# The order of the expert choice, the state's decay and the first norm inside one step of a state-space layer

## The diff under test

Three orders change; no operation is added or taken away. On VectorE the nine places of the choice are spread between the nine taps of the first half of the convolution; when there is no convolution any more, they run in one piece at the head of the step. On GpSimd the decay of the state comes first in a step. On ScalarE the first norm (x1) is applied behind the silu of z.

```diff
@@ gpsimd
             def step(t, par):
+                c, p = t - 2, par
+                if on(c):
+
+                    wait(pool, q_s, c - 1)
+                    pool.tensor_tensor(sdec[p], state[p], heads(cd_all, c), ALU.mult).then_inc(q_sd, 1)
                 c, p = t - 1, 1 - par
                 if on(c):
...
-                c, p = t - 2, par
-                if on(c):
-
-                    wait(pool, q_s, c - 1)
-                    pool.tensor_tensor(sdec[p], state[p], heads(cd_all, c), ALU.mult).then_inc(q_sd, 1)
@@ scalar
-                for c in at_step(x1_steps(), t):
-
-                    wait(act, q_rstd, 4 * (group_of(c) + 1))
-                    act.activation(u_res[:, c % RING, :], u_res[:, c % RING, :], ACT.Identity, bias=shift[:, c:c + 1],
-                                   scale=rstd[:, c:c + 1]).then_inc(q_x1, 1)
...
                     act.activation(zs[p], bank[2][:, :], ACT.Silu).then_inc(q_silz, 1)
+                for c in at_step(x1_steps(), t):
+
+                    wait(act, q_rstd, 4 * (group_of(c) + 1))
+                    act.activation(u_res[:, c % RING, :], u_res[:, c % RING, :], ACT.Identity, bias=shift[:, c:c + 1],
+                                   scale=rstd[:, c:c + 1]).then_inc(q_x1, 1)
@@ vector
+                def pick_step(i):
+
+                    if i == 0:
+                        pick_max()
+                    elif i == 1:
+                        pick_gap()
+                    elif i == 2:
+                        pick_first()
+                    elif i == 3:
+                        pick_lowest()
+                    elif i == 4:
+                        pick_onehot()
+                    else:
+                        count_before(i - PICK)
+
                 def taps(c, p, n):
 
                     wait(dve, q_tap, 2 * c + n + 1)
                     for k in range(HALO):
                         for m in range(BANK_TILES * n, BANK_TILES * (n + 1)):
+                            if n == 0:
+                                pick_step(BANK_TILES * k + m)
                             if k:
...
                 if on(t):
                     taps(t, par, 0)
-                pick_max()
+                else:
+                    for i in range(PICK + GMAX):
+                        pick_step(i)
...
-                pick_gap()
-                if on(c):
...
-                pick_first()
                 if on(t):
                     taps(t, par, 1)
-                pick_lowest()
...
-                pick_onehot()
...
-                count_before(0)
...
-                count_before(1)
...
-                count_before(2)
...
-                count_before(3)
```

## The program it belongs to

```python
zxbcdt = u @ in_proj_w
...
conv = sum((xp[:, i:i + L, :] * cw[i] for i in range(D_CONV))) + conv_bias
xBC = conv * jax.nn.sigmoid(conv)
...
y, _ = _ssd(x * dt[..., None], A[None, None, :] * dt, Bm, Cm, CHUNK)
y = y + D_param[None, None, :, None] * x
y = y.reshape(b, L, D_INNER)
y = y * (z * jax.nn.sigmoid(z))
y = y * jax.lax.rsqrt(jnp.mean(jnp.square(y), axis=-1, keepdims=True) + EPS) * norm_weight
return y @ out_proj_w
...
router_logits = x @ Wr
router_probs = jax.nn.softmax(router_logits, axis=-1)
expert_idx = jnp.argmax(router_probs, axis=-1)
p_max = jnp.max(router_probs, axis=-1, keepdims=True)
...
x = _layernorm(x + _L0_attn_ref(x, ...), axis=-1)
x = _layernorm(x + _L0_ffn_ref(x, ...), axis=-1)
```

## Where the time went without the edit

| what | value |
|---|---|
| time, median of 3 runs | 780.83 us (779.16 to 782.97) |
| the profiled execution | 779.71 us, its span 777.9 us |
| mean granted TensorE clock in it | 0.953 |
| TensorE busy | 693.7 us (89%) |
| VectorE busy | 548.8 us (71%) |
| GpSimd busy | 469.9 us (60%) |
| ScalarE busy | 451.0 us (58%) |
| taps of the convolution on VectorE, L1157 | 576 times, 341 ns each |
| mask products on GpSimd, L513 | 64 times, 1893 ns each |
| one operation of the choice, L1097 | 11 times, shortest 168, median 864, longest 5714 ns |
| state-space pipeline | about 40 to 465 us of the span |

### Profiler output for the unedited kernel

One profiled execution on the slowest core, in us unless ns is written; L12 is line 12 of the kernel. 1 busy time (PEld: TensorE's weight loads), 2 busy tenths in 40 slices (PEclk: granted clock), 3 DMA queues, 4 the chain that ended last, 5 costly groups with the idle time before them and its releaser, 6 DMA issues. The chain is left out here.

```text
span 777.9 us, 15012 instructions
## 1 busy us (share of the span) xinstructions
PE 693.7 (89%) x4956; PEld 571.1 (73%) x4956; DVE 548.8 (71%) x1480; ACT 451.0 (58%) x1092; POOL 469.9 (60%) x470
## 2 busy tenths in 40 slices
PE   6678999997999979979999833999999999999992
PEld 5555777675777757757776633999999999999992
DVE  2669999999999998999999952344444444454441
ACT  3478888885888859858888631433333333343330
POOL 1047668584886766848877663356666666766531
PEclk9889999998999989989999975999999999999996
DMA  8960000000113000002101102611011011111100
GB/s 279 366 228 1 1 3 15 28 15 14 28 28 123 30 14 22 22 14 82 26 17 35 36 28 77 248 42 42 29 40 39 29 39 41 31 38 37 35 2 0
DMA packets 33869, 43.27 MB, mean 56 GB/s; under 512 B 7709, under 2 KB 28961, under 8 KB 33666
## 3 DMA queue, kind: packets, MB, share of 16 engines
q1 hardware_dynamic: 28034, 32.92, 13.1%
q0 software_dynamic: 5760, 9.38, 4.1%
HBM read 33.60 MB, written 9.60 MB: 56 GB/s over the span
## 5 line engine op out<-in xcount | busy, mean ns | idle before, releaser
L1157 DVE SCALAR_TENSOR_TENSOR arena<-bank,arena 128x128 f32<-128x128 f32 x576 | 154.1, 341 | 12.0 <-ACT arena L900 11.6
L835 PE MATMUL bank<-arena 128*128 128x128 f32 x1248 | 147.2, 276 | 0.0
L835 PEld LDWEIGHTS bank<-arena 128*128 128x128 f32 x1248 | 144.1, 193 | 0.1
L513 POOL TENSOR_TENSOR one_pass<-arena 128x1024 fp32r<-128x1024 f32 x64 | 119.9, 1893 | 36.7 <-ACT arena L885 36.7
L847 PE MATMUL bank<-arena 128*128 (+1 forms) x624 | 141.0, 379 | 0.0
L1004 ACT ACTIVATE arena<-bank,arena 128x128 f32<-128x128 f32 x312 | 89.3, 370 | 83.5 <-PE bank L835 83.5
L847 PEld LDWEIGHTS bank<-arena 128*128 128x128 f32 x624 | 115.6, 190 | 14.1
L639 PEld LDWEIGHTS bank<-arena 128*128 128x128 f32 x768 | 98.1, 203 | 19.2 <-issue 16.1
L639 PE MATMUL bank<-arena 128*128 128x131 f32 x768 | 99.3, 288 | 5.5 <-DVE arena L1157 5.5
L503 POOL TENSOR_TENSOR arena<-arena 128x512 f32<-128x512 f32 x32 | 33.3, 1040 | 109.4 <-ACT arena L942 109.2
L1313 DVE TENSOR_TENSOR arena<-bank,arena 128x256 f32<-128x256 f32 x39 | 16.6, 425 | 102.5 <-PE bank L847 102.5
(11 more groups left out here) (162 smaller groups left out, 1246.0 us busy)
## 6 DMA issues: line engine op xcount, KB each, us to landing
arena<-in_L_ffn_W SPq DMA_DIRECT2D x16, 1024.0 KB, 9.7
arena<-in_L_attn_u SPq DMA_DIRECT2D x16, 256.0 KB, 5.2
arena<-in_L_attn_u SPq DMA_DIRECT2D x32, 128.0 KB, 2.4
x_rows<-arena SPq DMA_DIRECT2D x32, 128.0 KB, 2.1
arena<-in_L_attn_in_proj_w SPq DMA_DIRECT2D x1, 1280.0 KB, 9.5
arena<-in_L_ffn_b SPq DMA_DIRECT2D x1, 1024.0 KB, 10.3
arena<-x_rows,arena POOLq DMA_INDIRECT x39, 2.9
out<-arena POOLq DMA_INDIRECT x39, 2.5
```

Source lines behind the costliest of these rows:

```text
L513: pool.tensor_tensor(ub[part], heads(values_, c, P), masks[:, M_LE, :].unsqueeze(1) .broadcast_to([P, NH, P]), ALU.mult).then_inc(q_ub, 1)
L835: mm = pe.matmul(bank[(1, 6)[p] + m // 4][:, (m % 4) * P:(m % 4 + 1) * P], w1_cur[p][:, k, m * P:(m + 1) * P], xgT[p][:, k, :], start=(k = ...
L1157: dve.scalar_tensor_tensor(out=cv[p][:, m, :], in0=conv_in(m, k, P), scalar=cw_sb[:, m, k:k + 1], in1=cv[p][:, m, :], op0=ALU.mult, op1=AL ...
```

## Expected

VectorE and TensorE were taken as nearly full in the state-space stage, with waits in choosing steps on top. Saving 24 + 3 = 27 us, less about 4 and 1, gave net 22 us: 759 us, range 750 to 774.

## On the chip

Run time went up by 4.0%.

The kernel became slower: 812.22 us (median of 4 runs, 810.86 to 813.9) against 781.25 us. The ratio is 1.0399 with a 95% interval of 1.0366 to 1.0431.

What follows compares the result with a forecast made beforehand.

Steps and rivals of the forecast that it cites:

- What shuts VectorE out: In a choosing step, VectorE's two-SBUF-operand product on L1097 was shut out 5.70 us until GpSimd's large products ended.
- The choice mostly runs before the collision: Choice between the first taps: done about 3 us after they begin; GpSimd's scatter ends at 2.9 us, large products only then.
- occasional meetings of the last count with the decay: Choosing steps: the last count sometimes meets the decay, which now starts at once behind the scatter; about 4 us taken off.
- Three waits of 5.7 us would be saved, for 27 us: Five middle blocks of four steps: three save about 8 us each, two with shorter waits about 1.5 us: 24 + 3.
- The slower case: Last counts wait for GpSimd's whole run in nearly every choosing step: 12 to 14 us lost, about 794 us; chance 0.10.
- the tail: Last steps, where the choice stands in one piece at the head of a step: 1 us taken off.
- What a wait costs beyond itself: Four steps with one choice take 54.10 us against 45.2 for ordinary ones; the excess 8.9 us was put on the choice.
- The state addition would get free of the decay: Addition on L1222, 1.10 to 1.34 us against 0.68 undisturbed, gets free; in ordinary steps TensorE keeps the period.
- Moving the norm frees nothing that matters: Moving the normalisation on ScalarE frees the copy of x by 0.6 us, which is off the path.

## Review

### Why the prediction was wrong

The change made the kernel 3.99% slower, 812.22 us against 781.25 us (interval 3.66 to 4.31%); 759 us had been predicted, in a range of 750 to 774.

The main cause: in each step that chooses experts, from the second group of four chunks to the first group of two, one tiny VectorE operation of the choice with two operands in SBUF waited 7.46 to 7.50 us, until GpSimd had done the state's decay, two products of x and two mask products without a pause. There are six such waits; the kernel before had three long ones, of 5.7 us. When only the counts were given one operand in PSUM instead, everything else staying but for one copy per group, they took 0.15 to 0.17 us each and the kernel took 767.82 us; five of the six waits were gone and 44.4 us with them.

- **What shuts VectorE out: right.** The prediction read from a 5.70 us wait that VectorE was shut out while GpSimd worked through its products. The run with counts from PSUM confirms it. The Trainium skill, page "SBUF — State Buffer", section "SBUF: two separate sides", says that a VectorE instruction with two SBUF inputs and a GpSimd instruction that reads SBUF exclude each other and that whoever starts first holds the ports for its whole instruction. The exclusion agrees with these traces (7.46 us with two SBUF operands, 0.15 to 0.17 us with one). The length differs in these six steps: the wait lasted over five GpSimd instructions, so a price of one instruction, about 1 us, would have been too low. It agrees in others, with waits of 0.6 to 1.0 us.
- **"The choice mostly runs before the collision": wrong, and this step lost the sign.** It took the end of the scatter, 2.9 us behind the first tap, as the start of the danger, from a trace in which the product behind the scatter had to wait for the copy of x, which ended at 331.05, when the scatter was nearly over. With the decay early, GpSimd has an operation ready behind the scatter at once. The first count came 345.47 - 343.67 = 1.80 us behind the start of the choice and was caught 0.41 us after the scatter had begun, 0.70 us before the decay's recorded start. In the run with the decay put back behind the mask products, counts that began 0.21, 0.55 and 0.88 us into a scatter passed in 0.15 us each; there the next product was waiting for the copy of x.
- **The allowance of 4 us for "occasional meetings of the last count with the decay": mis-sized.** It was the first count, in every group of four but the first, and it waited 7.46 us, longer than the 5.70 us that the old place had cost in three steps. Busy time of the three kinds of operation concerned (the third one of the choice, the onehot and the counts) went from 36.2 to 54.5 us.
- **Three waits of 5.7 us would be saved, for 27 us: the waits went, but came back elsewhere, and were priced too high.** The third operation of the choice, which had them, fell from 20.9 to 1.9 us in all; the counts rose from 6.1 to 42.8 us. Even with the counts reading from PSUM the five blocks of four steps with one choice each took 47.9 to 48.1 us each, 17.6 us less than before in sum: 5.6 to 6.3 us in each block with a long wait where 8 us were forecast, and nothing in the two others where 1.5 us were.
- **The slower case was named with the right mechanism and the wrong price.** It had the last counts meet the decay and gave 794 us, with 54 us or more for each of five blocks of four steps; it was held for a chance of 0.10. The blocks took 48.9 to 57.4 us, 16.6 us more than before in sum, and the last steps, beyond the five blocks, another 14.5 us (66.2 us became 80.7 us): there the last group of four and the first of two were caught as well, and the prediction had allowed 1 us for the tail.
- **What a wait costs beyond itself was in the price, but not named.** The prediction priced a 5.7 us wait by whole blocks, at 8.9 us. TensorE shows why a wait costs more than its length. In the changed kernel it stood still for 7.25 us in such a step and then ran slowly: two matmuls of 1.13 us took 2.08 us, and the granted clock was 0.68 from 354.4 to 366 us, between its two levels of 1.2 and 2.4 GHz. Over the whole span TensorE was idle 25.4 us longer and busy 6.9 us longer, together the 32.3 us of the span.
- **The state addition would get free of the decay: wrong in part.** The addition of the state fell from 28.9 to 27.2 us over 32 steps, and the product behind it rose from 24.7 to 29.6 us: in steps with a scatter the decay now meets one or the other (1.92 us at 274.01 against 0.67 us undisturbed).
- **Moving the norm frees nothing that matters:** not tried alone, and open. Every run with a part undone kept it. It may have a part in the run with the decay put back: ScalarE began the copy of x 0.99 us after its exponentials (L931) there and 1.48 us after them in the kernel before. With the copy 0.5 us later the product of x would probably have come too late to catch the fourth count, an estimate from these two numbers.

The parts do not add up. With the choice between the taps and the decay at its old place the kernel took 793.33 us, with the early decay and the choice at its old places 805.21 us, with both 812.22 us. Each by itself brings an operation of the choice into the run of products, where it is caught for 6.7 us. With all three orders kept and only the scatter moved up behind the mask products, so that the decay was over before the copy of x was ready, the waits in the groups of four fell to 0.6 to 0.8 us and the kernel took 772.22 us, 1.2% less than before the change (interval 0.75 to 1.74%).

### What to carry to other kernels

Before a small VectorE operation with two SBUF operands is moved, look at what GpSimd will do at the new place in the new order, from the first operation that it can start without a wait, and price a meeting by up to the whole run of products, not by one. A semaphore wait between GpSimd's products may be worth keeping where VectorE has such operations: here a pause of 0.57 us in GpSimd went with waits of 0.6 to 0.8 us. That the pause itself shortens them was not shown, since waits of 1 us occur in runs without a pause too. Where the order can't be changed, one operand in PSUM takes the operation out of the contention (7.46 us became 0.15 to 0.17 us, for one copy of 0.18 us per group).

### What was not expected of the hardware

- A wait on GpSimd is not always over at the seam between two of its instructions. In the changed kernel the count that was caught ahead of the decay passed four seams and was released 0.02 us after the last product. In the kernel with the scatter moved up a count was released at the seam behind the product that had caught it (0.75 us at 327.24, when GpSimd's next product began at 327.92). The kernel before shows both in the same place: an operation caught 0.10 us behind the start of the second product of x waited 5.70 us at 332.33, and 1.00 us at 230.38, in the same order of GpSimd's products and without a pause in either. So neither the order nor the lack of a pause decides alone; what does stays open.

```profile
230.28 1.04 POOL L506 TENSOR_TENSOR arena<-arena 128x512 f32<-128x512 f32 x1
230.38 1.00 DVE L1097 SCALAR_TENSOR_TENSOR arena<-arena 128x32 f32<-128x32 f32 x1
...
231.28 3.74 POOL L513 TENSOR_TENSOR one_pass<-arena 128x1024 fp32r<-128x1024 f32 x2
...
332.23 1.05 POOL L506 TENSOR_TENSOR arena<-arena 128x512 f32<-128x512 f32 x1
```

- The exclusion began 0.70 us before the recorded start of the decay, while the scatter was under way. Counts passed during a scatter whose next product was not ready yet, so the scatter alone does not exclude; that the waiting decay already holds the way to SBUF is a reading, and no run tried it by itself.
